# Attention: the low half of one quarter of the exponentials moves from VectorE to GpSimd

**Trace summary.** How to read it: one execution, slowest core, us unless ns; L and a number is a source line. 1 busy time by engine, 2 the same in 40 slices (tenths; PEclk the granted TensorE clock), 3 DMA queues, 4 the chain that set the end, 5 groups by cost and what they waited for, 6 DMA issues and landing times.

```text
span 637.7 us, 14562 instructions
## 1 busy us (share of the span) xinstructions
PE 508.8 (80%) x5314; PEld 331.7 (52%) x5314; DVE 421.5 (66%) x925; ACT 321.5 (50%) x604; POOL 275.5 (43%) x306
## 2 busy tenths in 40 slices
PE   2397248962898888889779527999999999999878
PEld 1386114541555555556468513566666666666446
DVE  1765974544788888787667794766666666666235
ACT  2031164530778687776822501656566565656243
POOL 9201000016465555544410604888886666664100
PEclk9599558995799989898998658999999999999989
DMA  8800001579376567731210304565556556555194
GB/s 216 219 2 0 1 1 21 209 173 287 94 159 126 127 134 159 136 103 46 71 32 0 133 17 134 165 214 183 208 198 206 197 180 219 184 184 195 60 289 113
DMA packets 48339, 86.02 MB, mean 135 GB/s; under 512 B 6442, under 2 KB 35220, under 8 KB 47892
## 3 DMA queue, kind: packets, MB, share of 16 engines
q0 software_dynamic: 14288, 52.31, 25.4%
q1 hardware_dynamic: 33536, 32.42, 20.5%
q10 hardware_dynamic: 452, 0.40, 0.3%
HBM read 67.59 MB, written 17.38 MB: 133 GB/s over the span
## 4 chain that ended last, share of the span: by engine, by line
PE 52%; ACT 14%; DVE 13%; DMA 10%; SPq 5%; issue 4%; POOL 0%; POOLq 0%; DVEq 0%; ACTq 0%
PE ps L1514 17%; PE ps L1534 9%; ACT arena L694 4%; DMA qk_scratch<-weights 3%; DMA weights<-in_x 3%; PE ps L1524 3%; ACT xn L689 3%; PE ps L1210 2%; PE ps L1444 2%; PE ps L1258 2%; PE ps L1578 2%; DVE shared_c L908 2%; PE ps L1365 2%; PE ps L1506 1%; PE ps L1275 1%
## 5 line engine op out<-in xcount | busy, mean ns | idle before, releaser
L1514 PE MATMUL ps<-weights,shared_c 128*128 x516 | 125.2, 379 | 0.8 <-ACT shared_c L742 0.8
L747 ACT COPY arena<-ps 128x1024 f16<-128x1024 f16 x43 | 43.5, 1012 | 50.9 <-PE ps L1524 50.9
L1514 PEld LDWEIGHTS ps<-weights,shared_c 128*128 128x128 f16 x516 | 47.0, 98 | 41.7 <-issue 1.3
L1534 PE MATMUL ps<-weights,arena 128*128 x516 | 64.5, 274 | 2.4 <-ACT arena L747 2.4
L610 POOL DMA_INDIRECT y_scratch<-shared_c,dst_i x43 | 43.0, 999 | 40.1 <-DVE shared_c L1125 35.0
L1534 PEld LDWEIGHTS ps<-weights,arena 128*128 128x128 f16 x516 | 46.5, 97 | 25.2 <-issue 19.1
L1365 PE MATMUL ps<-identb,onesb 128*128 128x512 bf16 x182 | 57.8, 412 | 0.0
L583 POOL DMA_INDIRECT shared_c<-x_scratch,src_i x43 | 41.2, 959 | 37.0 <-DVE tab L1108 24.5
L595 POOL DMA_INDIRECT arena<-in_b,tab x43 | 47.9, 1115 | 13.1 <-issue 13.1
L689 ACT ACTIVATE xn<-ps,shift 128x512 f32<-128x512 f32 x32 | 22.4, 700 | 58.2 <-PE ps L1275 58.0
L742 ACT COPY shared_c<-ps 128x512 f16<-128x512 f16 x43 | 25.2, 586 | 51.3 <-PE ps L1506 51.3
(11 more groups left out here) (248 smaller groups left out, 1205.4 us busy)
## 6 DMA issues: line engine op xcount, KB each, us to landing
stage<-in_L_ffn_W POOLq DMA_DIRECT2D x24, 256.0 KB, 3.1
weights<-in_L_ffn_W POOLq DMA_DIRECT2D x24, 256.0 KB, 3.7
qk_scratch<-weights SPq DMA_DIRECT2D x8, 564.0 KB
arena<-qk_scratch SPq DMA_DIRECT2D x32, 141.0 KB, 4.8
weights<-in_x SPq DMA_DIRECT2D x3, 1024.0 KB, 15.1
v_scratch<-weights SPq DMA_DIRECT2D x17, 136.0 KB, 4.1
x_scratch<-shared_c SPq DMA_DIRECT2D x3, 768.0 KB, 3.7
arena<-qk_scratch SPq DMA_DIRECT2D x32, 70.5 KB, 5.0
```

Of the source, the lines that this page charges most:

```text
L747: nc.scalar.copy(sT[:, t.z, :, :, :].rearrange("p s m n -> p (s m n)"), bank(2).bitcast(fp16)).then_inc(a_sT, 1)
L1514: last = mm(o, xt[:, z, x, k, :], wres[:, s, bass.ds(e, 1), c:c + HID].rearrange("p e n -> p (e n)"), start=(k + x + s == 0), stop=(k == K ...
L1534: last = mm(o, sT[:, t.z, x, m, :], wres[:, s, bass.ds(e, 1), c:c + D].rearrange("p e n -> p (e n)"), start=(m + x + s == 0), stop=(m == M ...
```

**Starting point.**

| what | before |
|---|---|
| median of 3 runs | 645.35 us (644.2 to 647.0) |
| the profiled execution | 639.63 us, span 637.7 us |
| PE (TensorE) busy | 508.8 us, 80% |
| DVE (VectorE) busy | 421.5 us, 66% |
| ACT (ScalarE) busy | 321.5 us, 50% |
| POOL (GpSimd) busy | 275.5 us, 43% |
| POOL line 576, both forms, x48 | 29.3 us and 28.8 us, means 1223 and 1201 ns |
| DVE line 984, both forms, x64, from 162.5 to 319 us | medians 692 and 684 ns |

**Computes.**

```python
q, k, v = (split_heads(x @ w + b) for w, b in ((wq, bq), (wk, bk), (wv, bv)))
att = einsum('bhqd,bhkd->bhqk', q, k) * scale
att = softmax(where(causal, att, -inf), axis=-1)
y = einsum('bhqk,bhkd->bhqd', att, v)
h = h + (y @ wp + bp)
...
h = silu((X @ W1 + b1) * (X @ W3 + b3))
mixed = sum(topk_w * topk(h @ W2 + b2))
```

**Modification.** GpSimd gets the subtraction for quarter 3 of each batch, behind its subtraction of the batch's second piece of expert weights and ahead of the issue of the next load, with a semaphore of its own (`c_pl`). VectorE keeps quarters 0, 1, 2 and the last queries, so that its counter `d_pl` rises by 4 in a batch where it rose by 5, and all waits on it are renumbered. TensorE waits for `c_pl` too before quarters 2 and 3, and ScalarE before it overwrites `pm[1]` in the next batch.

```diff
--- before.py
+++ after.py
@@ -314,7 +314,7 @@
         s_gy = [sem(f"outputs_in{g}") for g in range(len(TG))]
 
         c_const = sem("consts_ready"); c_id = sem("ident_ready"); c_i0 = sem("consts_step"); c_hb = sem("h_plus_bp"); c_hf = sem("h_plus_bf")
-        c_w = sem("w_split"); c_x2l = sem("x2_lo"); c_br = sem("v_ones_ready")
+        c_w = sem("w_split"); c_x2l = sem("x2_lo"); c_pl = sem("exp_lo_of_last_quarter"); c_br = sem("v_ones_ready")
 
         d_ = sem("vector_steps"); d_h0 = sem("h_tail_zeroed"); d_q0 = sem("stacks_zeroed")
         d_ve = sem("var_ready"); d_wg = sem("wT_scaled");
@@ -461,7 +461,8 @@
                     sp.wait_ge(p_pv, b + 1)
                     load_values(b + NS)
 
-            sp.wait_ge(d_pl, 5 * B)
+            sp.wait_ge(d_pl, 4 * B)
+            sp.wait_ge(c_pl, B)
             sp.dma_start(wf[:, :, :], A["L0_ffn_Wf"].rearrange("(k p) n -> p k n", p=P)).then_inc(s_wf, 16)
             for g, (t0, n) in enumerate(GG):
                 sp.wait_ge(c_x2l, g + 1)
@@ -575,6 +576,12 @@
                     pool.wait_ge(c_w, NEAR)
                 nc.gpsimd.tensor_tensor(wres[:, 1, u // 6, o:o + WU], rings[ring_slot(u)], wres[:, 0, u // 6, o:o + WU],
                                         ALU.subtract).then_inc(c_w, 1)
+                if u % 3 == 1:
+                    b = u // 3
+                    pool.wait_ge(a_ph, 5 * b + 4)
+                    hs = quarter_heads(3)
+                    nc.gpsimd.tensor_tensor(pw[:, 1, hs, :].rearrange("p h q -> p (h q)"), pm[1],
+                                            pw[:, 0, hs, :].rearrange("p h q -> p (h q)"), ALU.subtract).then_inc(c_pl, 1)
                 if ring_next(u) is not None:
                     pool.wait_ge(c_w, u + 1)
                     load_w(ring_next(u))
@@ -684,8 +691,12 @@
                 for hf in range(2):
                     act.wait_ge(p_St, 3 * b + hf + 1)
                     for q in range(2):
-                        if 4 * b + 2 * hf >= 2:
-                            act.wait_ge(d_pl, 5 * b + 2 * hf + q - 1 if hf else 5 * b - 2 + q)
+                        if hf:
+                            act.wait_ge(d_pl, 4 * b + q + 1)
+                        elif b and q:
+                            act.wait_ge(c_pl, b)
+                        elif b:
+                            act.wait_ge(d_pl, 4 * b - 1)
                         nc.scalar.activation(pm[q], bank(2 + q), ACT.Exp, bias=shift[:, 0:1], scale=SCALE).then_inc(a_ex, 1)
                     if b and not hf:
                         act.wait_ge(p_pv, b)
@@ -698,7 +709,7 @@
                         keep_attended(b - 2)
                 act.wait_ge(p_St, 3 * b + 3)
                 if b:
-                    act.wait_ge(d_pl, 5 * b)
+                    act.wait_ge(d_pl, 4 * b)
                 nc.scalar.activation(pl_words[:, 0:H * TL].rearrange("p (r c) -> p r c", r=2), rest_scores(0, HALF * TL),
                                      ACT.Exp, bias=shift[:, 0:1], scale=SCALE)
                 nc.scalar.activation(pl_words[0:TL, H * TL:2 * H * TL].rearrange("p (r c) -> p r c", r=2),
@@ -955,7 +966,6 @@
                                        op0=ALU.mult, op1=ALU.subtract).then_inc(d_mc, 1)
                 if lo_of is not None:
                     exp_lo(lo_of, 2)
-                    exp_lo(lo_of, 3)
                 dve.wait_ge(p_mT, b + 1)
                 if b >= 2:
                     dve.wait_ge(s_mrow[b % 2], 32 * (b // 2))
@@ -1002,8 +1012,9 @@
                 exp_lo(b, 1)
                 if b + 1 < B:
                     maxima(b + 1, 2, lo_of=b)
-                for u in range(2 if b + 1 == B else 4, 5):
-                    exp_lo(b, u)
+                if b + 1 == B:
+                    exp_lo(b, 2)
+                exp_lo(b, 4)
             normalise(B - 1)
 
 
@@ -1376,7 +1387,9 @@
                     if u % 2 == 0:
                         if u:
                             keep_warm(7, 2)
-                        pe.wait_ge(d_pl, 5 * b + 2 + u)
+                        pe.wait_ge(d_pl, 4 * b + 2 + u // 2)
+                        if u:
+                            pe.wait_ge(c_pl, b + 1)
                     hs = quarter_heads(u)
                     for hd in range(hs.start, hs.stop):
                         for x, y in TERMS:
@@ -1388,7 +1401,7 @@
                 z = b % NS
                 HK = H // KD
                 keep_warm(7, 2)
-                pe.wait_ge(d_pl, 5 * b + 5)
+                pe.wait_ge(d_pl, 4 * b + 4)
                 for k in range(KD):
                     o = bank(7)[0:QR, HK * (HD + 1) * k:HK * (HD + 1) * (k + 1)]
                     hs = slice(HK * k, HK * (k + 1))
```

**Outcome.**

| | before | after |
|---|---|---|
| median of 4 runs | 645.29 us (644.2 to 647.0) | 679.84 us (677.97 to 683.78) |
| profiled execution, span | 637.7 us | 676.1 us |
| attention: first exponentials of batch 0 to those of batch 15 | 152.5 us (160.32 to 312.84) | 187.9 us (158.27 to 346.16) |
| granted clock in that stretch | 0.95 | 0.86 |

What follows compares the result with a forecast made beforehand. No engine is full in attention; a loop of waits through ScalarE, VectorE and TensorE sets the pace. Twelve batches of 1.9 us and four of 1.1 make 27 us, plus 2 us for the clock: 674 us, range 664 to 687.

Steps and rivals of the forecast that it cites:

- TensorE's wait for GpSimd: Attention loop: TensorE needs GpSimd's quarter for the second half of the weighing, which would begin 2.2 us later, at 250.03.
- The delay in GpSimd: GpSimd, in program order: weight subtraction from 247.55, then the exponentials' subtraction, 1.22 us each, ending near 250.0.
- The loop: Waits through ScalarE, VectorE and TensorE in attention: 0.3 us of slack used up, 1.9 us carried into the next batch.
- The four batches in which TensorE was late before: Four or so attention batches with TensorE already late: the second half of the weighing moves only 1.1 us later.
- The granted clock, 2 us: TensorE idle about 2 us longer per attention batch; if the clock falls there, filler matmuls lengthen, adding 2 us.
- VectorE's freed 0.69 us per batch: One subtraction fewer per attention batch frees little: VectorE's next critical task waits for ScalarE anyway.
- The rival by which GpSimd's result would be there before TensorE asks: TensorE held by something else in attention; VectorE's 0.69 us in sixteen batches comes back, 634 us; chance of faster 0.02.

**Why the prediction was right, and which term was too small.**

The prediction named TensorE's wait for GpSimd as the cause and gave 674 us (664 to 687); 679.84 us was measured. The mechanism was right. That the number lies in the range is in part luck: of the 35.4 us that the attention grew in the profiled executions, the wait at full clock makes 24.6, close to the forecast, and the granted clock 10.8 where the forecast had 2. The range reached 13 us above the forecast and covered that without a reason given for it. The steps, one by one:

- The cause of the slowdown: GpSimd begins the batch's weight subtraction as soon as ScalarE's weight copy is done and does the exponentials' subtraction behind it, so TensorE gets the last quarter 2.13 us later in each batch (3.66 us after the start of ScalarE's copy, before 1.53). Shown by the order alone: with the exponentials' subtraction ahead of the weights' the kernel took 649.97 us and not 679.84. Shown by the wait alone: an extra subtraction on GpSimd that nobody waits for, added to the kernel before, left it at 644.28 us, and TensorE's wait for that subtraction brought it to 694.5.
- The delay in GpSimd was put at 2.2 us, from 1.22 us for each subtraction; it was 2.13, with 1.15 and 1.14. The 1.22 was that of a subtraction overlapped by VectorE's for quarter 3 (247.07 to 247.75), which the change takes away: so overlapped, GpSimd's instruction ends 1.0 us after VectorE's.
- The loop was to carry 1.9 us of it in twelve batches and 1.1 in four others, 27 us together over sixteen. At full clock a batch went from 9.97 to 11.61 us, 1.64 and not 1.9; 24.6 us over the fifteen between the first exponentials of the first batch and of the last. The missing part lies in the last queries' weighing: its first matmul came after an idle stretch before (0.26 us of the chain) and follows without a gap after (0.06). The four batches in which TensorE was late before grew by 0.8, 2.6, 2.3 and 1.0 us: less than the others on the average, but not evenly, as the low clock now fell on other batches.
- The granted clock, 2 us, is the term that was mis-sized. It was counted on the filler matmuls alone. But in ten of the fifteen batches the clock fell behind the 2 us of idle time and stayed low through the last queries' weighing, the transposes and the next scores, all of which are on the chain: that stretch took 3.51 us at 0.53, before 2.15 at 1.00. Over the attention, the time above fifteen full-clock batches was 2.97 us before (152.52 less 15 times 9.97) and 13.74 after (187.89 less 15 times 11.61): 10.8 us. Some 0.9 of the 2.97 lie in two batches at a clock of 1.00, one of which waited 0.5 us for a transfer, so the clock's part is if anything larger. Where in the batch the clock is low decides what it costs: before, it was low ahead of the weighing's second half, and a batch took 10.5 to 10.6 us, 0.6 more than at full clock; after, it was low behind the wait, where TensorE has no slack, and a batch took 1.1 to 1.7 us more. With eight more filler matmuls in the wait the clock stayed up behind it in all fifteen batches, the attention was 8.2 us shorter and the kernel took 668.56 us. The Trainium skill, "TensorE: Matmul & The Clock Gate", section "What's actually happening", says that the default state of the clock is the throttled one and that activity releases it. The runs agree: the kernel with more matmuls is the faster one.
- VectorE's freed 0.69 us per batch was said to return little, and the loss was indeed there in full. It returned something indirectly: with the wait in place and VectorE's fourth subtraction put back, GpSimd ended 0.46 us later in a batch and the kernel took 694.5 us.
- Contention between the two engines was not in the forecast at all. VectorE's subtraction for the last queries went from 0.59 to 1.59 us, the most striking change of any row, and cost nothing in the changed kernel: it ended at 266.38, and TensorE came for it at 266.9.
- The rival by which GpSimd's result would be there before TensorE asks, so that the kernel gets faster, did not come about: TensorE waited 27.3 us ahead of the weighing in all, 2.02 in a typical batch. In the two batches in which the low clock made TensorE late it hardly waited, but in all sixteen the second half began 3.65 to 3.67 us after the start of ScalarE's copy.

The sum: the two terms, 24.6 us of wait and 10.8 of clock, make the 35.4 us of the attention by the way they are counted, as the second is what the first leaves; that it is the clock rests on the granted clock of each stretch and on the kernel with more fillers. The rest of the span is 3.0 us longer after (488.2 against 485.2). There the time ahead of the attention is 2.1 us shorter and that from the last batch's start on is 5.1 longer; in the four kernels of the experiments that last stretch is also 328.3 to 329.7 us (before 324.9), the one whose time equals that of the kernel before included, so most of it is between executions.

**What to carry to other kernels.**

An engine with half its time free is not free at the moment that counts: look at what stands ahead in its program order when the input becomes ready. Here the same work behind another instruction cost 34 us and ahead of it 6. And where TensorE is made to idle on a chain that it shares, read the granted clock of the stretch behind the wait and price every matmul in it, not only the wait. Fillers in the wait can buy the clock back, but at a low clock they can outlast the wait. A row that nearly tripled may be off the path; follow the chain before blaming it.

**What the runs showed of the hardware.**

- VectorE's and GpSimd's subtractions, each with two operands in SBUF, shut each other out for almost the whole instruction. VectorE's of 0.59 us, alone, ended 0.45 us after GpSimd's where it came second: at 266.38 after 265.93 in the changed kernel, at 263.08 after 262.63 with GpSimd's two subtractions in the other order. GpSimd's of 1.14 us, alone, ended 1.01 us after VectorE's (261.05 and 262.06) where GpSimd came second, in the kernel with VectorE's fourth subtraction back in place and TensorE waiting for GpSimd. A reduction of VectorE that reads PSUM kept its 1.21 us beside a GpSimd subtraction (266.30 and 266.47 in the changed kernel). The Trainium skill, "SBUF — State Buffer", section "Who interferes with whom", says that a VectorE instruction with two SBUF inputs contends with a GpSimd one that reads SBUF, that what they share is an exclusive lock, and that the order of issue decides who blocks; the rows agree.
- A few hundredths of a microsecond decide who pays. In the changed kernel both instructions start at 264.79, while GpSimd's subtraction before it lasts until 264.82, and VectorE took 1.59 us: it waited out a second GpSimd instruction. With VectorE's fourth subtraction back in place VectorE starts at 260.46 and GpSimd at 260.52, and GpSimd took 1.54.
- After much the same idle time the clock fell in some batches and not in others: in the changed kernel it stayed up behind waits of 1.75, 1.79 and 1.98 us and fell to 0.53 for the rest of the batch behind one of 2.02, and fell behind one of 1.56 too. What decides between them these runs do not settle. In the kernel with VectorE's fourth subtraction back, whose wait is 0.46 us longer, it fell behind the wait in fourteen of fifteen batches; in the one with eight more fillers, which left 0.3 us or less of idle time there, in none.
